# Feed-forward of a vision tower: scaling two chunks with one VectorE instruction, and six PSUM banks for the up products

### What is the reference?

```python
def _L0_ffn_ref(x, Wg, W1, b1, W2, b2):
    probs = softmax(einsum('btd,de->bte', x, Wg))
    top_p, _ = top_k(probs, 2)
    top_p = top_p / sum(top_p, axis=-1, keepdims=True)
    out = zeros_like(x)
    for i in range(2):
        w_in = x * top_p[..., i:i + 1]
        h = gelu(einsum('btd,edf->ebtf', w_in, W1) + b1[:, None, None, :])   # 8 experts, dff 512
        out = out + einsum('ebtf,efd->btd', h, W2) + sum(b2, axis=0)
    return out
h = h + _L0_ffn_ref(_layernorm(h), ...)
```

### What was edited?

`scale_two` scales chunks c and c + 1 (c even) with one instruction over two PSUM banks, and takes the place of `scale` for all chunks but the first four; it waits for both up products and for the GELUs of both chunks whose places it overwrites. The up products go round banks 0 to 5. The last router's logits move from bank 5 to bank 7.

```diff
@@ -110,6 +110,7 @@
                          weight_rows[g:g + 1, :, :].rearrange("a i t -> a (i t)").unsqueeze(0).broadcast_to([128, 1, 2 * T])).then_inc(scales_in, 16)
 
         DEPTH = 4
+        BANKS = 6
         FFN_AHEAD = 4
         W2_PARTS = 8
         up_done = sem("up_done")
@@ -162,9 +163,9 @@
 
         def up(pe, g, c):
             n = FC * g + c
-            if n >= DEPTH:
-                pe.wait_ge(scaled_done, n - DEPTH + 1)
-            to = psum[:, c % DEPTH, 0:T]
+            if n >= BANKS:
+                pe.wait_ge(scaled_done, n - BANKS + 1)
+            to = psum[:, n % BANKS, 0:T]
             ws = slice(c * D, c * D + D)
             pe.matmul(to, w1_hi[:, ws], f_halves[:, g, 0, :], start=True, stop=False)
             pe.matmul(to, w1_hi[:, ws], f_halves[:, g, 1, :], start=False, stop=False)
@@ -176,6 +177,15 @@
                                     psum[:, c % DEPTH, 0:T].unsqueeze(1).broadcast_to([128, 2, T]),
                                     scales[:, g, :].rearrange("p (i t) -> p i t", i=2),
                                     ALU.mult).then_inc(scaled_done, 1)
+
+        def scale_two(dve, g, c, to):
+            n = FC * g + c
+            dve.wait_ge(up_done, n + 2)
+            at, bank = c % DEPTH, n % BANKS
+            nc.vector.tensor_tensor(to[:, at:at + 2, :].rearrange("p c (i t) -> p c i t", i=2),
+                                    psum[:, bank:bank + 2, 0:T].unsqueeze(2).broadcast_to([128, 2, 2, T]),
+                                    scales[:, g, :].rearrange("p (i t) -> p i t", i=2).unsqueeze(1).broadcast_to([128, 2, 2, T]),
+                                    ALU.mult).then_inc(scaled_done, 2)
 
         def router(pe, a, bank):
             pe.wait_ge(ffn_x_done, a + 1)
@@ -1091,7 +1101,7 @@
 
             SUM = (6, 7)
             LAST_ROUTER, LAST_TOP, LAST_RATIO, LAST_WEIGHTS = 7, 8, 12, 16
-            LAST_BANK = 5
+            LAST_BANK = 7
             LAST_HALVES = 4
             HIGH_LAG, LOW_LAG = 2, 4
 
@@ -1131,6 +1141,7 @@
                     up(pe, 0, c)
                 for c in range(LEAD, FC):
                     if c == LAST_ROUTER:
+                        pe.wait_ge(top_done, LAST)
                         router(pe, LAST, LAST_BANK)
                     up(pe, 0, c)
                     down(0, c - LEAD, 0)
@@ -1154,11 +1165,11 @@
 
             @block.vector
             def _(dve):
-                def scale_chunk(g, c):
+                def scale_chunks(g, c):
                     n = FC * g + c
                     if n >= DEPTH:
-                        dve.wait_ge(gelu_done, n - DEPTH + 1)
-                    scale(dve, g, c, scaled)
+                        dve.wait_ge(gelu_done, n - DEPTH + 2)
+                    scale_two(dve, g, c, scaled)
 
                 def low_hidden(g, c):
                     part = part_count(g, c)
@@ -1183,8 +1194,8 @@
                                                    in1=residual[:, slice(g * T, g * T + T)], op0=ALU.add, op1=ALU.add).then_inc(result_done, 1)
 
                 def chunk(g, c):
-                    if g > 0 or c >= FFN_AHEAD:
-                        scale_chunk(g, c)
+                    if c % 2 == 0 and (g > 0 or c >= FFN_AHEAD):
+                        scale_chunks(g, c)
                     at = c - LOW_LAG
                     if in_parts(at % FC) and not (g == 0 and at < 0):
                         low_hidden(g if at >= 0 else g - 1, at % FC)
```

### Where does the old version spend its time?

One profiled execution on the slowest core, in us unless ns is written; L12 is line 12 of the kernel. 1 busy time (PEld: TensorE's weight loads), 2 busy tenths in 40 slices (PEclk: granted clock), 3 DMA queues, 4 the chain that ended last, 5 costly groups with the idle time before them and its releaser, 6 DMA issues. The chain is left out here.

```text
span 621.3 us, 15836 instructions
## 1 busy us (share of the span) xinstructions
PE 577.5 (93%) x6073; PEld 347.8 (56%) x6073; DVE 489.3 (79%) x758; ACT 427.9 (69%) x678; POOL 434.4 (70%) x432
## 2 busy tenths in 40 slices
PE   9677999999999999789878799999999999999997
PEld 9334556656656665546545355555555555555554
DVE  4344777776757777867558999999999999999996
ACT  0053666655656566536458898988898898989895
POOL 0005566566565666667617799999999899999996
PEclk9798999999999999988799999999999999999999
DMA  8853334234344221323300100000000000000000
GB/s 197 229 142 89 102 109 128 89 101 129 113 127 122 87 89 61 118 81 124 93 22 5 26 2 14 1 14 1 14 1 15 1 0 14 2 14 1 13 2 13
DMA packets 22328, 38.89 MB, mean 63 GB/s; under 512 B 5132, under 2 KB 14476, under 8 KB 22252
## 3 DMA queue, kind: packets, MB, share of 16 engines
q1 hardware_dynamic: 20848, 34.41, 18.7%
q10 hardware_dynamic: 1404, 3.46, 2.2%
HBM read 23.38 MB, written 1.63 MB: 40 GB/s over the span
## 5 line engine op out<-in xcount | busy, mean ns | idle before, releaser
L1263 POOL TENSOR_TENSOR hidden<-act_out 128x392 f32<-128x392 f32 x256 | 268.0, 1067 | 30.2 <-ACT act_out L1220 20.0
L1220 ACT ACTIVATE act_out<-arena,vec 128x784 f32<-128x784 f32 x256 | 234.4, 943 | 32.8 <-DVE arena L175 26.0
L175 DVE TENSOR_TENSOR arena<-psum,scales 128x784 f32<-128x784 f32 x256 | 241.1, 968 | 8.6 <-PE psum L171 4.5
L1128 PE MATMUL psum<-hidden,arena 128*128 128x392 f32 x384 | 157.3, 493 | 0.4 <-POOL hidden L1263 0.4
L796 POOL TENSOR_TENSOR k_sum<-straight,turned 128x392 f32<-128x392 f32 x32 | 34.2, 1069 | 87.4 <-DMA turned<-crossed 87.4
L169 PE MATMUL psum<-f_halves,w_hi 128*128 128x392 f16 x256 | 84.2, 329 | 2.6 <-PEq L213 2.5
L171 PE MATMUL psum<-f_halves,w_lo 128*128 128x392 f16 x256 | 84.3, 329 | 0.0
L170 PE MATMUL psum<-f_halves,w_hi 128*128 128x392 f16 x256 | 84.2, 329 | 0.0
L1128 PEld LDWEIGHTS psum<-hidden,arena 128*128 128x128 f32 x384 | 68.4, 190 | 14.4 <-POOL hidden L1263 0.8
L836 PE MATMUL psum<-arena 120*128 120x392 f32 x128 | 51.8, 539 | 1.1 <-DMA arena<-in_patches 1.1
L170 PEld LDWEIGHTS psum<-f_halves,w_hi 128*128 128x128 f16 x256 | 25.0, 98 | 47.7 <-issue 43.3
(11 more groups left out here) (145 smaller groups left out, 1193.4 us busy)
## 6 DMA issues: line engine op xcount, KB each, us to landing
turned<-crossed SPq DMA_DIRECT2D x128, 98.0 KB, 2.3
arena<-in_patches SPq DMA_DIRECT2D x30, 367.5 KB, 4.3
arena<-in_w SPq DMA_DIRECT2D x16, 256.0 KB, 3.8
scales<-weight_rows SPq DMA_DIRECT2D x8, 392.0 KB, 4.0
out<-result SPq DMA_DIRECT2D x8, 196.0 KB, 1.9
shifts<-in_shifted_w SPq DMA_DIRECT2D x2, 600.0 KB, 10.4
shifts<-in_shifted_w ACTq DMA_DIRECT2D x2, 600.0 KB, 10.9
qkv_raw<-in_w_qkv ACTq DMA_DIRECT2D x1, 768.0 KB, 23.4
```

The lines of the kernel that those rows point to most:

```text
L175: nc.vector.tensor_tensor(to[:, c % DEPTH, :].rearrange("p (i t) -> p i t", i=2), psum[:, c % DEPTH, 0:T].unsqueeze(1).broadcast_to([128, ...
L1128: pe.matmul(to, w2_sb[:, c, :], hidden[:, c % HIDDEN, :], start=(c == 0), stop=False).then_inc(down_done, 1)
L1220: nc.scalar.activation(act_out[:, c % DEPTH, :], scaled[:, c % DEPTH, :], ACT.Gelu, bias=vec[:, V_B1 + c:V_B1 + c + 1]).then_inc(gelu_done, 1)
L1263: nc.gpsimd.tensor_tensor(hidden[:, c % HIDDEN, :], act_out[:, c % DEPTH, 0:T], act_out[:, c % DEPTH, T:2 * T], ALU.add).then_inc(hidden_d ...
```

### How fast was the old version?

| | |
|---|---|
| time, median of 3 runs | 621.92 us (618.81 to 624.68) |
| the profiled execution | 623.13 us, span 621.3 us |
| busy over the span | PE 577.5, DVE 489.3, ACT 427.9, POOL 434.4 us |
| busy from 320 to 340 us (20 us) | PE 14.91, DVE 17.61, ACT 16.32, POOL 13.34 us |
| busy from 500 to 550 us (50 us) | PE 50.00, DVE 48.07, ACT 44.79, POOL 47.00 us |
| granted TensorE clock, 320 to 621 us | 1.00 |
| GpSimd's addition (L1263) | 256 of 1067 ns |
| a VectorE product of 392 fp32 elements out of PSUM (L691, attention) | 64 of 554 ns |

### What happened to the run time?

Change in run time: +8.3%.

The changed kernel takes 674.44 us (668.52 to 677.82) against 622.71 us for the kernel before on the same chip: a ratio of 1.0828, 95% interval 1.0779 to 1.0878. The change costs about 52 us.

A forecast was written before the change was run, and what follows sets the result against it. TensorE set the pace at 4.44 us per four chunks; pairing would make a VectorE-TensorE loop of 4.91 us the bound. 0.47 us extra over 56 fours is 26 us, giving 648 us, range 632 to 659.

The forecast's parts named there:

- TensorE set the pace before: Steady feed-forward of the kernel before: TensorE busy all the time, 4.44 us for four chunks, with VectorE close behind.
- the banks would bring nothing: PSUM banks for the up products: more of them let TensorE run ahead, which it does already.
- The estimate of 1.80 us: VectorE's joined scaling of two chunks: 1.80 us in place of 1.94 for two single scalings.
- the saving earns nothing: VectorE, steady part: 0.28 us freed per four chunks, gaining nothing because this engine doesn't end the chain.
- the mechanism: Feed-forward: pairing lengthens a loop through VectorE and TensorE from about 4.1 us, hidden, to 4.91 us per four chunks.
- the low half's term of the sum: VectorE's low half within the lengthened loop: 0.64 us, followed by 0.1 us for its release to TensorE.
- The prediction's loop of 4.91 us: Per four chunks: low half 0.64, release 0.1, TensorE 2.32, release 0.1, pair 1.75 to the next issue.
- TensorE's part: In the loop, from the first down product needing the low half to the end of the second up product: 2.32 us.
- the release to the pair: In the loop, from the end of TensorE's second up product to the scaling behind it: about 0.1 us.
- the 56 fours: Groups of four chunks in the steady 250 us, each charged 0.47 us, together 26 us.
- The second loop: Low half, pair, two GELUs of 0.944 us and high half of 0.513: about 4.7 us, also over 4.44.

### Why was the prediction right on the direction and wrong on the size?

**What held.** TensorE set the pace before: 50.00 of 50 us busy. That the banks would bring nothing held: with the six banks alone the kernel took 622.94 us against 622.97 for before. The estimate of 1.80 us for one instruction that scales two chunks held too (1.785). That the saving earns nothing, as VectorE did not end the chain, no run shows by itself; every run with the joined waits was slower than before. And the mechanism held: a loop through the joined instruction sets the pace.

**The main cause of the slowdown.** The joined scaling of two chunks (the pair) waits for the odd chunk's up product. Behind it in VectorE's order stands the low half, the fp16 remainder of every fourth chunk; TensorE's down products need it, and TensorE makes the next odd up product only behind those. This loop sets 5.19 us per four chunks where TensorE alone needs 4.44, and 64 times 0.75 us is 48 of the 52 us; in the profiled executions the feed-forward, from ScalarE's table load ahead of the GELUs to the end, went from 299.2 to 347.3 us. Two runs show the loop's two parts. With the pair's waits kept but two scalings of 784 elements behind them, the kernel took 653.68 us, the feed-forward 330.0 and the low half 632 ns: 31 us come with the waits, without the long instruction. With the low half reading PSUM in place of its second SBUF operand in 49 of 64 cases (which leaves most of the subtraction out), the changed kernel took 650.61 us instead of 674.44, and the feed-forward 330.8: some 16 us come from the low half's wait for GpSimd, and 31 and 16 make up 47 of the 48. With that edit (in 42 cases) and the down products eight chunks behind the up products in place of six, which takes them out of the loop, it took 642.02 us with a round of 4.54 us, pairs and all; what the remaining 18 us of feed-forward are was not taken apart.

**The step that failed: the low half's term of the sum.** The prediction's loop of 4.91 us had 0.64 for the low half and 0.1 for its release; the trace after has 1.02 for the two. TensorE's part (2.32 in both), the release to the pair (0.14 for 0.1) and the pair (1.71 for 1.75) are right within 0.04 us, so nearly all of the 0.28 us missed is the low half, 0.96 us long where 0.64 was put. Over the 56 fours that the prediction counted that is 16 us of the 26 by which the time lay above the 648 us forecast.

The 0.64 us came from one low half of the kernel before, begun at 502.51 us, 0.22 us before an addition of GpSimd's ended; it ended 0.42 us behind that addition. Behind a pair the low half arrives in the middle of an addition, at 514.75 with the addition running to 515.29, and again ends 0.42 us after it. A duration taken from a row was taken for a property of the instruction, though it held the time left of another engine's instruction. The trace of before could have warned of it: its low halves lasted from 551 to 1387 ns.

The trace shows one instruction held until the other engine's has ended; the Trainium skill has a rule for that, on the page "SBUF — State Buffer", section "SBUF: two separate sides": a VectorE operation with two SBUF inputs and a GpSimd operation that reads SBUF exclude each other, and the one that starts first keeps the ports for its whole instruction. This case's rows agree: 551 ns with one operand from PSUM and 1101 ns with both from SBUF, in one run.

**A second, smaller step.** The prediction counted 56 fours and charged nothing for the first group of 32 chunks. From 356 to 373 us of it after, the loop runs there too, and is longer, as VectorE also makes the low half of a down weight (L1186) between pair and low half. One round:

```profile
361.46 0.66 DVE L1186 SCALAR_TENSOR_TENSOR w_lo<-arena,w_hi 128x128 f16<-128x128 f32 x1
362.05 0.55 DVE L1180 SCALAR_TENSOR_TENSOR hidden_lo<-hidden,hidden_hi 128x392 f16<-128x392 f32 x1
...
367.49 0.55 DVE L1180 SCALAR_TENSOR_TENSOR hidden_lo<-hidden,hidden_hi 128x392 f16<-128x392 f32 x1
```

The round is 5.44 us, with no addition in the low half's way. From its first addition to that of the next group the whole first group took 48.9 us, and 41.3 before: 7.6 us of the 26. The granted clock was lower there (0.69 from 330 to 340 us, 1.00 before), but with the six banks alone it was 0.79 in the same stretch and the group took 41.3 us.

**The second loop** (low half, pair, two GELUs, high half), put at about 4.7 us (its terms add up to 4.8), exists as described: with the first loop cut it took over. Its size went wrong in the same way: 5.17 us where the low half met additions, 4.54 where it couldn't. So moving the down products to eight chunks behind the up products, with nothing else, helped little: 668.39 us.

### What carries over to other kernels?

Joining two instructions into one also joins their waits and their place in program order: before doing it, follow each loop from the joined instruction through the other engines and back, and add it up against the period of the bottleneck; here 0.30 us of VectorE's time saved per four chunks was paid with 0.75 us per four chunks. A term of such a sum must be taken with what it meets in its new place: for a VectorE instruction with two SBUF operands, ask when GpSimd's instruction beside it ends, and look at the minimum, median and maximum of its length. When a loop is cut and the time hardly moves, look whether the waits have changed names; another loop of the same length may stand right behind it.

### What did the runs show of the hardware?

A low half with both operands from SBUF ended 0.42 us behind the end of the addition that was running when it started (515.29 to 515.71; 0.42 to 0.43 us in all 51 cases after with over 0.15 us of the addition left), and its median length went from 558 to 956 ns with nothing changed in it; one with an operand from PSUM took 551 ns, though in 44 of 49 cases an addition was running. The holding goes both ways: before, 58 additions began inside a low half and ended 0.87 to 0.90 us behind its end, as the one at 529.56 that took 1.19 us where others took 1.02; after, only 4 did. So the pairing turned round who waits for whom, from GpSimd, whose delay cost TensorE nothing (it was busy 199.56 of 200 us), to VectorE's low half, which stood in the loop. The pair, with one operand from PSUM, kept to 1776 to 1794 ns in all its 126 instructions, additions or not.
